# Eigenvectors of a tridiagonal matrix: the polynomial recurrence in eight spans side by side

## The chip, the cores and the metric

The kernel runs on one core of one Trainium2 chip, as one program. The metric is the device time of one execution in microseconds (us), lower is better; a figure for a kernel is the median of several runs. Durations of single instructions come from one profiled execution. The engines are TensorE (PE; PEld is its weight load), VectorE (DVE), ScalarE (ACT), GpSimd (POOL) and the queue engine SyncE (SP). All data is float32 and every tile spans 128 partitions.

## The reference, cut to what matters

Four graph layers with residuals and layer norms are applied to x (128 batches, 128 nodes, 128 features). The second layer needs all eigenvectors of the normalised Laplacian of the 128-node graph:

```python
deg = jnp.sum(A, axis=0) + jnp.sum(A, axis=1) - jnp.diagonal(A)
d_inv_sqrt = jnp.where(deg > 0, jax.lax.rsqrt(deg), 0.0)
L_norm = d_inv_sqrt[:, None] * (jnp.diag(deg) - A) * d_inv_sqrt[None, :]
_, U = jnp.linalg.eigh(L_norm)
agg = jnp.einsum('mn,bnd->bmd', U.T, features)
h = jax.nn.relu(agg @ W1 + b1)
out = h @ W2 + b2
return jnp.einsum('nm,bmd->bnd', U, out)
```

The other three layers use the graph without an eigendecomposition (the first one with short LSTMs over the nodes).

## The kernel before, in words

The program is a row of blocks, each closed by a barrier of all engines: the graph's matrices, the reduction of the Laplacian to a tridiagonal matrix (`reduction_stage`, `bands_stage`), the first layer with the search for the eigenvalues woven into VectorE's idle time (`layer0_stage` with the class `Multisection`), the eigenvectors (`vectors_stage`, L727 to L938), and then the second, third and fourth layers. The change touches `vectors_stage` alone.

At its start each of the 128 partitions holds one eigenvalue, and all rows of the tridiagonal matrix are in every partition (`T.dB`, `T.eB`). VectorE makes `X` (diagonal minus eigenvalue, scaled; 128 places in two directions, from the top and from the bottom) and `ee` (the squared couplings in both directions), L802 to L809. Then come the characteristic polynomials of the leading parts, by the recurrence p(i+2) = X(i) p(i+1) - ee(i) p(i), both directions at once. The tile `poly` keeps them in eight spans (`SPANS`) of 16 places (`LENGTH`), with two places carried over; at a span's end they are divided by a size, so that they neither overflow nor vanish.

One of the 128 steps is one `couple` (L814, the product of ee and p(i), two elements) and two `grow` (L819, one fused multiply and subtract of one element for each direction, the X value being a per-partition scalar). Four short instructions in the last steps of a span take its size and reciprocal, and one (L849) scales into the next span. L854 adds 1e-27 everywhere, L855 takes the reciprocals of all 288 values, and L856 and L857 give pivots and their reciprocals. What follows (L861 to L932) finds the place of the smallest twist residual, forms the vector by scans, norms it and sets its sign; TensorE then turns it and multiplies by the reduction's orthogonal matrix (L784 to L787), and two copies (L937, L938) end the block.

Order on VectorE is kept by one semaphore: `done` lets an instruction count it up when it has ended, `own(n)` waits for the count n, and `link` does both, so that the next instruction starts only when this one has ended. GpSimd sets twelve constants at the block's start, for which VectorE waits (`set_up`), and takes the inverse root of the squared norm (L779). The next layer's block begins with the loads of its weights and with the statistics of the layer norm on VectorE (L1018).

Rows of the search (L651 to L720) are quoted below, since they are short instructions of similar shape: there `term`, `coupled` and the polynomials have 64 elements (two directions, 32 grid points), and GpSimd counts sign agreements (L609) beside it.

Of the kernel before, what the change touches and what calls it, by code (L numbers as in the profile page):

```python
# [5 lines left out]
P = 128  # L6
ALU = mybir.AluOpType
ACT = mybir.ActivationFunctionType
F32 = mybir.dt.float32
AX_X = mybir.AxisListType.X  # L10
# [177 lines left out]
class Links:  # L188
# [6 lines left out]
    def done(self, ins):  # L195
        self.n += 1
        ins.then_inc(self.sem, 1)
        return self.n
# [528 lines left out]
def vectors_stage(nc, c, T, basis, basisT):  # L727
    with ExitStack() as ctx:
        t = Tools(nc, ctx, "vectors")
# [7 lines left out]
        LENGTH = 16  # L737
        SPANS = P // LENGTH
        scaled_e = t.sb("off_diagonal_scaled", [P, P + 1])
        ee = t.sb("both_off_squared", [P, P, 2])  # L740
        X = t.sb("shifted_diagonals", [P, P, 2])
        poly = t.sb("polynomials", [P, SPANS, LENGTH + 2, 2])
        inverse = t.sb("inverse_polynomials", [P, SPANS, LENGTH + 2, 2])
        coupled = t.sb("coupled_terms", [P, 2, 2])
        size = t.sb("sizes", [P, 3, 2])
        D = t.sb("pivots", [P, SPANS, LENGTH, 2])
        R = t.sb("pivot_reciprocals", [P, SPANS, LENGTH, 2])
        rising = t.sb("factors_before_twist", [P, P + 1])
# [6 lines left out]
        set_up = t.sem("merge_weights_set")  # L755
# [6 lines left out]
        links = Links(t.sem("chain"))  # L762
# [4 lines left out]
        @block.gpsimd  # L767
        def _(pool):

            for n, w in enumerate((1.0, 8.0, 1.0, 64.0, 1.0, 8.0, 1.0)):  # L770
                nc.gpsimd.memset(weights[:, n:n + 1], w).then_inc(set_up, 1)
            nc.gpsimd.iota(order[:], pattern=[[-1, P]], base=P, channel_multiplier=0,
                           allow_small_or_imprecise_dtypes=True).then_inc(set_up, 1)
            nc.gpsimd.memset(rising[:, 0:1], 0.0).then_inc(set_up, 1)
            nc.gpsimd.memset(falling[:, P:P + 1], 0.0).then_inc(set_up, 1)
            nc.gpsimd.memset(poly[:, 0, 0, :], 0.0).then_inc(set_up, 1)
            nc.gpsimd.memset(poly[:, 0, 1, :], 1.0).then_inc(set_up, 1)
            pool.wait_ge(norm2_ready, 1)
            nc.gpsimd.tensor_tensor(RN, NN, c["neg_half"][:, 0:1], ALU.pow).then_inc(root_ready, 1)  # L779

# [9 lines left out]
        def _(dve):  # L790
            V = nc.vector
            done = links.done

            def own(value):

                dve.wait_ge(links.sem, value)

            def link(ins):
                own(done(ins))

            dve.wait_ge(set_up, 12)
            done(V.tensor_scalar(CNT, T.spacing[:], 0.5 * (GRID + 1), T.start[:], ALU.mult, ALU.add))  # L802
            done(V.tensor_scalar(scaled_e[:], eB[:], T.factor[:], None, ALU.mult))
            link(V.reciprocal(W, T.factor[:]))
# [3 lines left out]
            done(V.tensor_tensor(ee[:, :, 0], scaled_e[:, 0:P], scaled_e[:, 0:P], ALU.mult))  # L808
            link(V.tensor_tensor(ee[:, :, 1], scaled_e[:, P:0:-1], scaled_e[:, P:0:-1], ALU.mult))  # L809

            def couple(i):

                q, j = divmod(i, LENGTH)
                return V.tensor_tensor(coupled[:, i % 2, :], poly[:, q, j, :], ee[:, i, :], ALU.mult)  # L814

            def grow(i, way):

                q, j = divmod(i, LENGTH)
                return V.scalar_tensor_tensor(poly[:, q, j + 2, way:way + 1], poly[:, q, j + 1, way:way + 1],  # L819
                                              X[:, i, way:way + 1], coupled[:, i % 2, way:way + 1],  # L820
                                              ALU.mult, ALU.subtract)

            link(couple(0))
            for i in range(P):
                q, j = divmod(i, LENGTH)

                own(links.n - 1)
                done(grow(i, 0))
                if j < LENGTH - 1:
                    own(links.n - 1)  # L830
                    done(couple(i + 1))
                own(links.n - 1)
                done(grow(i, 1))
                if q < SPANS - 1:

                    if j == LENGTH - 6:
                        done(V.scalar_tensor_tensor(size[:, 0, :], poly[:, q, j, :], -1.0, poly[:, q, j, :],
                                                    ALU.mult, ALU.max))
                    if j == LENGTH - 5:
                        done(V.scalar_tensor_tensor(size[:, 1, :], poly[:, q, j, :], -1.0, poly[:, q, j, :],  # L840
                                                    ALU.mult, ALU.max))
                    if j == LENGTH - 4:
                        done(V.scalar_tensor_tensor(size[:, 2, :], size[:, 0, :], 1e-30, size[:, 1, :],
                                                    ALU.add, ALU.add))
                    if j == LENGTH - 3:
                        done(V.reciprocal(size[:, 2, :], size[:, 2, :]))
                    if j == LENGTH - 1:
                        own(links.n)
                        link(V.tensor_tensor(poly[:, q + 1, 0:2, :], poly[:, q, LENGTH:LENGTH + 2, :],  # L849
                                             size[:, 2, :].unsqueeze(1).to_broadcast([P, 2, 2]), ALU.mult))  # L850
                        link(couple(i + 1))
            own(links.n)

            link(V.tensor_scalar(poly[:], poly[:], 1e-27, None, ALU.add))  # L854
            link(V.reciprocal(inverse[:], poly[:]))  # L855
            done(V.tensor_tensor(D[:], poly[:, :, 2:, :], inverse[:, :, 1:LENGTH + 1, :], ALU.mult))  # L856
            link(V.tensor_tensor(R[:], poly[:, :, 1:LENGTH + 1, :], inverse[:, :, 2:, :], ALU.mult))  # L857
# [1352 lines left out]
```

## Time and profile before

| | us |
|---|---|
| median of 3 runs (lowest to highest) | 2315.14 (2311.68 to 2315.72) |
| the profiled execution's time | 2313.83 |
| its span | 2312.1 |
| VectorE busy in the span | 1455.3 (63%) |
| TensorE busy in the span | 1805.4 (78%) |
| the block of the eigenvectors: VectorE's first instruction / last copy | 1347.68 / 1426.78 |

The span is what the profiler saw of the execution from first to last instruction; the time is a little longer. Busy time is the time in which an engine had at least one instruction running; instructions that overlap are counted once. Positions in the trace are given in us from the span's start.

### The profile page before, as it was taken

How to read it: one execution, taken by the hardware profiler on the slowest of the kernel's cores; microseconds unless marked ns; L12 is line 12 of the kernel's file. 1: busy time of each engine (PE TensorE's matmuls, PEld its weight loads, DVE VectorE, ACT ScalarE, POOL GpSimd, SP SyncE). 2: the span in 40 equal slices, each digit the busy share in tenths (PEclk: the TensorE clock that was granted, in tenths of full speed). 3: DMA queues.
4: the chain of work that ended last, by engine and by line, in shares of the span. 5: the costliest groups of instructions: out<-in, count | busy, mean ns of one | idle time of the engine just before them, and what ended most of it. 6: DMA issues, size and time to landing. Idle time of an engine off the chain costs nothing. (4 is left out here: it accounts for less than half of the span.)

```text
span 2312.1 us, 27252 instructions
## 1 busy us (share of the span) xinstructions
PE 1805.4 (78%) x7726; PEld 1236.7 (53%) x7726; DVE 1455.3 (63%) x6371; ACT 1227.2 (53%) x3035; POOL 275.7 (12%) x263
## 2 busy tenths in 40 slices
PE   3555455569889989988898810988876999999999
PEld 2444444446565646564655510655533677776776
DVE  7999999647877787787878797666655122111220
ACT  3444444456566565756676501777775444444442
POOL 1000000011310221121212201221200000000000
PEclk9999999979999999999999965999987999999999
DMA  3000000010000000000000000000022000000000
GB/s 151 1 1 1 1 1 1 1 42 0 1 1 1 1 0 1 1 1 1 1 1 1 1 0 6 37 37 37 37 84 81 10 19 19 19 10 19 19 19 19
DMA packets 14198, 39.39 MB, mean 17 GB/s; under 512 B 2784, under 2 KB 5216, under 8 KB 13664
## 3 DMA queue, kind: packets, MB, share of 16 engines
q1 hardware_dynamic: 14048, 37.65, 4.5%
q8 instruction: 63, 1.03, 0.2%
q14 instruction: 87, 0.71, 0.1%
HBM read 20.86 MB, written 16.78 MB: 16 GB/s over the span
## 5 line engine op out<-in xcount | busy, mean ns | idle before, releaser
L1321 ACT ACTIVATE layer_gates<-layer_bank,layer_gate_bias 128x256 f32<-128x256 f32 (+2 forms) x624 | 330.6, 557 | 127.2 <-PE layer_bank L1257 116.8
L1257 PE MATMUL layer_bank<-layer_state,layer_w_hh 128*128 128x256 f32 (+2 forms) x768 | 272.4, 436 | 0.0
L1048 ACT ACTIVATE layer_normed<-network_x,layer_norm_shift,layer_norm_scale 128x128 f32<-128x128 f32 x400 | 165.5, 480 | 128.7 <-DVE layer_norm_shift L1040 128.7
L2003 PE MATMUL layer_bank<-layer_mixed,layer_w 128*128 128x512 f32 x512 | 223.5, 592 | 0.0
L1255 PE MATMUL layer_bank<-layer_nodes_by_two,layer_w_ih 128*128 128x512 f32 x416 | 194.7, 602 | 8.3 <-DVE layer_nodes_by_two L1416 4.9
L303 PE MATMUL reduction_ps_x<-reduction_spread 128*128 128x128 f32 (+62 forms) x252 | 87.2, 444 | 135.8 <-DVE reduction_spread L392 131.9
L1257 PEld LDWEIGHTS layer_bank<-layer_state,layer_w_hh 128*128 128x128 f32 x768 | 145.3, 189 | 67.2 <-issue 30.6
L1034 POOL TENSOR_TENSOR layer_norm_scale<-layer_norm_variance,constant_neg_half 128x8 f32<-128x8 f32 x52 | 92.5, 1779 | 629.7 <-DVE layer_norm_variance L1029 629.7
L1255 PE MATMUL layer_bank<-layer_nodes_by_three,layer_w_ih 128*128 128x336 f32 x352 | 134.7, 482 | 31.7 <-DVE layer_nodes_by_three L1424 26.6
L2003 PEld LDWEIGHTS layer_bank<-layer_mixed,layer_w 128*128 128x128 f32 x512 | 95.5, 190 | 111.4 <-issue 111.4
L2120 DVE COPY layer_last<-layer_bank 128x512 f32<-128x512 f32 x32 | 22.1, 690 | 210.6 <-PE layer_bank L2014 210.6
L1255 PE MATMUL layer_bank<-layer_nodes_by_four,layer_w_ih 128*128 128x256 f32 x480 | 139.8, 385 | 17.9 <-DVE layer_nodes_by_four L1439 8.6
L308 PE MATMUL reduction_ps_av_rows<-graph_lap,reflectors_columns 128*128 128x127 f32 (+62 forms) x252 | 87.0, 443 | 76.6 <-DVE reflectors_columns L363 76.6
L2107 DVE TENSOR_TENSOR network_x<-network_x,layer_back_bank 128x512 f32<-128x512 f32 x32 | 21.3, 685 | 198.5 <-PE layer_back_bank L1959 198.5
L303 PEld LDWEIGHTS reduction_ps_x<-reduction_spread 128*128 128x128 f32 x252 | 63.3, 312 | 146.8 <-DVE reduction_spread L392 142.6
L2065 ACT ACTIVATE layer_hidden<-layer_bank 128x512 f32<-128x512 f32 x128 | 75.5, 595 | 119.9 <-PE layer_bank L2003 119.9
L1255 PEld LDWEIGHTS layer_bank<-layer_nodes_by_two,layer_w_ih 128*128 128x128 f32 x416 | 76.7, 191 | 112.9 <-issue 74.0
L1325 ACT ACTIVATE layer_cell_tanh<-layer_cell 128x256 f32<-128x256 f32 (+2 forms) x176 | 90.0, 512 | 87.5 <-DVE layer_cell L1410 58.4
L2014 PEld LDWEIGHTS layer_bank<-layer_w,layer_hidden 128*128 128x128 f32 x1024 | 116.9, 192 | 4.3 <-issue 4.3
L2014 PE MATMUL layer_bank<-layer_w,layer_hidden 128*128 128x128 f32 x1024 | 118.1, 275 | 0.0
L308 PEld LDWEIGHTS reduction_ps_av_rows<-graph_lap,reflectors_columns 128*128 128x128 f32 x252 | 63.1, 311 | 100.6 <-DVE reflectors_columns L363 100.6
L1255 PEld LDWEIGHTS layer_bank<-layer_nodes_by_four,layer_w_ih 128*128 128x128 f32 x480 | 88.7, 190 | 40.5 <-DVE layer_nodes_by_four L1439 13.5
(375 smaller groups left out, 3822.1 us busy)
## 6 DMA issues: line engine op xcount, KB each, us to landing
x_kept<-network_x SPq DMA_DIRECT2D x16, 512.0 KB, 2.6
network_x<-x_kept SPq DMA_DIRECT2D x16, 512.0 KB, 3.5
result<-network_x SPq DMA_DIRECT2D x32, 256.0 KB, 2.0
layer_w_ih<-in_w_ihT SPq DMA_DIRECT2D x1, 1024.0 KB, 4.9
layer_w_hh<-in_w_hhT SPq DMA_DIRECT2D x1, 1024.0 KB, 7.0
layer_w<-in_l_w SPq DMA_DIRECT2D x1, 512.0 KB, 4.3
layer_w<-in_l_w SPq DMA_DIRECT2D x1, 256.0 KB, 4.1
layer_wg<-in_wg SPq DMA_DIRECT2D x2, 64.0 KB, 5.9
```

The costliest lines, as they stand in the source:

```text
L303: MM(ps_x[:, 0:1 + n], spread[:, first:first + 1].to_broadcast([P, P]), spread[:, first:1 + P], start=True, stop=True).then_inc(spread_rea ...
L308: MM(av_rows[:, 0:n], v.to_broadcast([P, P]), lap[:, first:], start=True, stop=True).then_inc(product_ready, 1)
L1034: self.rooted[s].done(self.nc.gpsimd.tensor_tensor(self.scale[s][:], self.variance[s][:], self.c["neg_half"][:], ALU.pow), "root")
L1048: ins = self.nc.scalar.activation(out[:, b, :], x[:, b, :], ACT.Relu, bias=self.shift[s][:, b:b + 1], scale=self.scale[s][:, b:b + 1])
L1255: mm = MM(out, w_ih[:, p - 1, q * P:(q + 1) * P], x, start=True, stop=(j == 0))
L1257: mm = MM(out, w_hh[:, p - 1, q * P:(q + 1) * P], state[s][:, 0:columns_of(p)], start=False, stop=True)
L1321: activated[s].done(A(gate[s][:, q, 0:n], tile(s, ("gate", *step, q))[:, 0:n], ACT.Tanh if q == 2 else ACT.Sigmoid, bias=bias[:, k:k + 1]) ...
L1325: activated[s].done(A(tanh[s][:, 0:n], cell[s][:, 0:n], ACT.Tanh), ("tanh", *step))
L2003: mm = MM(to[:], w2[:, k, m * P:(m + 1) * P], T2[s][:, k, :, :], start=(k == 0), stop=(k == 1))
L2014: mm = MM(to[:, b * P:(b + 1) * P], R[s][:, m, b, :], w3[:, m, :], start=(m == 0), stop=(m == 3))
L2065: activated[s].done(A(R[s][:, m, :, :], as_graphs(tile(s, ("lin2", h, m))[:]), ACT.Relu), ("relu2", h, m))
L2120: combined[s].done(V.tensor_copy(V3[s][:], as_graphs(tile(s, ("lin3", h))[:])), ("copy3", h))
```

## The change

Every span of 16 places gets two solutions of the recurrence, one that starts from (1, 0) and one that starts from (0, 1), in the tile `pair` (place, kind of solution, span, direction). As neither depends on the span before, one instruction serves all eight spans, both solutions and both directions, 32 elements; 16 steps are left instead of 128. In a step `term` = X p(i+1) replaces the fused form (X is no longer one scalar for the instruction), and the subtraction of `coupled` stands behind it.

The two last places of each span's solutions are a 2x2 matrix, `across`, scaled by the sum of its magnitudes. The values with which each span really starts, `entry`, follow from span to span by a 2x2 product, with a scale taken from the entry's own size on the way. `poly` is then the sum of the two solutions times the two entry values, over all 288 places, and the constant 1e-27 is added in the same instruction. GpSimd sets four halves of `pair`'s first two places and the first entry's two values: sixteen constants in all. From the reciprocal of `poly` on, nothing is changed.

```diff
--- before.py
+++ after.py
@@ -741,8 +741,17 @@
         X = t.sb("shifted_diagonals", [P, P, 2])
         poly = t.sb("polynomials", [P, SPANS, LENGTH + 2, 2])
         inverse = t.sb("inverse_polynomials", [P, SPANS, LENGTH + 2, 2])
-        coupled = t.sb("coupled_terms", [P, 2, 2])
-        size = t.sb("sizes", [P, 3, 2])
+        pair = t.sb("span_solutions", [P, LENGTH + 2, 2, SPANS, 2])
+        coupled = t.sb("coupled_terms", [P, 2, 2, SPANS, 2])
+        term = t.sb("next_term", [P, 2, SPANS, 2])
+        magnitude = t.sb("span_magnitudes", [P, 2, 2, SPANS, 2])
+        span_scale = t.sb("span_scales", [P, SPANS, 2])
+        across = t.sb("transfers", [P, 2, 2, SPANS, 2])
+        entry = t.sb("span_entries", [P, SPANS, 2, 2])
+        scaled_entry = t.sb("scaled_entry", [P, 2, 2])
+        product = t.sb("transfer_products", [P, 2, 2, 2])
+        size = t.sb("entry_sizes", [P, 2, 2])
+        entry_scale = t.sb("entry_scales", [P, 2, 2])
         D = t.sb("pivots", [P, SPANS, LENGTH, 2])
         R = t.sb("pivot_reciprocals", [P, SPANS, LENGTH, 2])
         rising = t.sb("factors_before_twist", [P, P + 1])
@@ -773,8 +782,10 @@
                            allow_small_or_imprecise_dtypes=True).then_inc(set_up, 1)
             nc.gpsimd.memset(rising[:, 0:1], 0.0).then_inc(set_up, 1)
             nc.gpsimd.memset(falling[:, P:P + 1], 0.0).then_inc(set_up, 1)
-            nc.gpsimd.memset(poly[:, 0, 0, :], 0.0).then_inc(set_up, 1)
-            nc.gpsimd.memset(poly[:, 0, 1, :], 1.0).then_inc(set_up, 1)
+            for n in range(2):
+                for kind in range(2):
+                    nc.gpsimd.memset(pair[:, n, kind], float(n == kind)).then_inc(set_up, 1)
+                nc.gpsimd.memset(entry[:, 0, n, :], float(n)).then_inc(set_up, 1)
             pool.wait_ge(norm2_ready, 1)
             nc.gpsimd.tensor_tensor(RN, NN, c["neg_half"][:, 0:1], ALU.pow).then_inc(root_ready, 1)
 
@@ -798,7 +809,7 @@
             def link(ins):
                 own(done(ins))
 
-            dve.wait_ge(set_up, 12)
+            dve.wait_ge(set_up, 16)
             done(V.tensor_scalar(CNT, T.spacing[:], 0.5 * (GRID + 1), T.start[:], ALU.mult, ALU.add))
             done(V.tensor_scalar(scaled_e[:], eB[:], T.factor[:], None, ALU.mult))
             link(V.reciprocal(W, T.factor[:]))
@@ -808,50 +819,63 @@
             done(V.tensor_tensor(ee[:, :, 0], scaled_e[:, 0:P], scaled_e[:, 0:P], ALU.mult))
             link(V.tensor_tensor(ee[:, :, 1], scaled_e[:, P:0:-1], scaled_e[:, P:0:-1], ALU.mult))
 
-            def couple(i):
-
-                q, j = divmod(i, LENGTH)
-                return V.tensor_tensor(coupled[:, i % 2, :], poly[:, q, j, :], ee[:, i, :], ALU.mult)
-
-            def grow(i, way):
-
-                q, j = divmod(i, LENGTH)
-                return V.scalar_tensor_tensor(poly[:, q, j + 2, way:way + 1], poly[:, q, j + 1, way:way + 1],
-                                              X[:, i, way:way + 1], coupled[:, i % 2, way:way + 1],
-                                              ALU.mult, ALU.subtract)
-
-            link(couple(0))
-            for i in range(P):
-                q, j = divmod(i, LENGTH)
-
-                own(links.n - 1)
-                done(grow(i, 0))
+            def of_step(v, j):
+
+                return v[:, j::LENGTH, :].unsqueeze(1).to_broadcast([P, 2, SPANS, 2])
+
+            def couple(j):
+                return done(V.tensor_tensor(coupled[:, j % 2], pair[:, j], of_step(ee, j), ALU.mult))
+
+            first_coupled = couple(0)
+            grown = first_coupled
+            for j in range(LENGTH):
+                own(grown)
+                multiplied = done(V.tensor_tensor(term[:], pair[:, j + 1], of_step(X, j), ALU.mult))
                 if j < LENGTH - 1:
-                    own(links.n - 1)
-                    done(couple(i + 1))
-                own(links.n - 1)
-                done(grow(i, 1))
-                if q < SPANS - 1:
-
-                    if j == LENGTH - 6:
-                        done(V.scalar_tensor_tensor(size[:, 0, :], poly[:, q, j, :], -1.0, poly[:, q, j, :],
-                                                    ALU.mult, ALU.max))
-                    if j == LENGTH - 5:
-                        done(V.scalar_tensor_tensor(size[:, 1, :], poly[:, q, j, :], -1.0, poly[:, q, j, :],
-                                                    ALU.mult, ALU.max))
-                    if j == LENGTH - 4:
-                        done(V.scalar_tensor_tensor(size[:, 2, :], size[:, 0, :], 1e-30, size[:, 1, :],
-                                                    ALU.add, ALU.add))
-                    if j == LENGTH - 3:
-                        done(V.reciprocal(size[:, 2, :], size[:, 2, :]))
-                    if j == LENGTH - 1:
-                        own(links.n)
-                        link(V.tensor_tensor(poly[:, q + 1, 0:2, :], poly[:, q, LENGTH:LENGTH + 2, :],
-                                             size[:, 2, :].unsqueeze(1).to_broadcast([P, 2, 2]), ALU.mult))
-                        link(couple(i + 1))
-            own(links.n)
-
-            link(V.tensor_scalar(poly[:], poly[:], 1e-27, None, ALU.add))
+                    couple(j + 1)
+                own(multiplied)
+                grown = done(V.tensor_tensor(pair[:, j + 2], term[:], coupled[:, j % 2], ALU.subtract))
+            own(grown)
+
+            ends = pair[:, LENGTH:LENGTH + 2]
+            link(V.scalar_tensor_tensor(magnitude[:], ends, -1.0, ends, ALU.mult, ALU.max))
+            link(V.tensor_reduce(span_scale[:], magnitude[:].rearrange("p i k q w -> p q w (i k)"), AX_X, ALU.add))
+            link(V.tensor_scalar(span_scale[:], span_scale[:], 1e-30, None, ALU.add))
+            link(V.reciprocal(span_scale[:], span_scale[:]))
+            link(V.tensor_tensor(across[:].rearrange("p i k q w -> p (i k) (q w)"),
+                                 ends.rearrange("p i k q w -> p (i k) (q w)"),
+                                 span_scale[:].rearrange("p q w -> p (q w)").unsqueeze(1)
+                                 .to_broadcast([P, 4, 2 * SPANS]), ALU.mult))
+
+            link(V.tensor_copy(entry[:, 1], across[:, :, 1, 0, :]))
+            for q in range(1, SPANS - 1):
+                at = entry[:, q]
+                if q > 1:
+                    link(V.tensor_tensor(scaled_entry[:], at,
+                                         entry_scale[:, (q - 1) % 2].unsqueeze(1).to_broadcast([P, 2, 2]), ALU.mult))
+                    at = scaled_entry[:]
+                done(V.tensor_tensor(product[:], across[:, :, :, q, :],
+                                     at.unsqueeze(1).to_broadcast([P, 2, 2, 2]), ALU.mult))
+                multiplied = links.n
+                if q < SPANS - 2:
+                    taken = done(V.scalar_tensor_tensor(size[:], entry[:, q], -1.0, entry[:, q], ALU.mult, ALU.max))
+                own(multiplied)
+                grown = done(V.tensor_tensor(entry[:, q + 1], product[:, :, 0, :], product[:, :, 1, :], ALU.add))
+                if q < SPANS - 2:
+                    own(taken)
+                    link(V.scalar_tensor_tensor(entry_scale[:, q % 2], size[:, 0, :], 1e-30, size[:, 1, :],
+                                                ALU.add, ALU.add))
+                    done(V.reciprocal(entry_scale[:, q % 2], entry_scale[:, q % 2]))
+                own(links.n)
+
+            def along(n):
+
+                return entry[:, :, n, :].unsqueeze(2).to_broadcast([P, SPANS, LENGTH + 2, 2])
+
+            of_span = pair[:].rearrange("p j k q w -> p k q j w")
+            done(V.tensor_tensor(poly[:], of_span[:, 0], along(0), ALU.mult))
+            link(V.tensor_tensor(inverse[:], of_span[:, 1], along(1), ALU.mult))
+            link(V.scalar_tensor_tensor(poly[:], poly[:], 1e-27, inverse[:], ALU.add, ALU.add))
             link(V.reciprocal(inverse[:], poly[:]))
             done(V.tensor_tensor(D[:], poly[:, :, 2:, :], inverse[:, :, 1:LENGTH + 1, :], ALU.mult))
             link(V.tensor_tensor(R[:], poly[:, :, 1:LENGTH + 1, :], inverse[:, :, 2:, :], ALU.mult))
```

## Rows read from the trace of the kernel before

**Rows 1.** Windows: length, busy us (instructions) of each engine, granted TensorE clock, DMA.

```profile
1347.00:1349.50 2.50, 0.00 (x0) 0.00 (x0) 1.75 (x8) 0.00 (x0) 0.59 (x12) 0.50 0.01 3
1349.50:1405.30 55.80, 0.00 (x0) 0.00 (x0) 54.94 (x420) 0.00 (x0) 0.00 (x0) 0.50 0.00 0
```

**Rows 2.** Timeline around the block: start, us, what, and idle time before it.

```profile
1347.51 0.10 POOL L776 MEMSET vectors_polynomials<- 128x2 f32 x1
...
1347.55 0.10 POOL L777 MEMSET vectors_polynomials<- 128x2 f32 x1
...
1347.68 0.21 DVE L802 TENSOR_SCALAR vectors_scalars<-tridiagonal_grid_spacing,ridiagonal_bracket_start 128x1 f32<-128x1 f32 x1 [0.91 <-POOL vectors_polynomials L777]
...
1419.19 0.58 POOL L779 TENSOR_TENSOR vectors_scalars<-vectors_scalars,constant_neg_half 128x1 f32<-128x1 f32 x1 [71.54 <-DVE vectors_scalars L905]
...
1424.33 0.18 PEld L784 LDWEIGHTS vectors_ps_z<-constant_ident,vectors_vectorsT 128*128 128x128 f32 x1 [84.90 <-DVE vectors_vectorsT L932]
...
1433.84 0.29 DVE L1018 BATCH_NORM_STATS2 layer_norm_stats<-network_x 128x6 f32<-128x128 f32 x1 [6.77 <-issue]
```

**Rows 3.** Groups by form in 1344 to 1442 us, VectorE.

```profile
L819 DVE SCALAR_TENSOR_TENSOR vectors_polynomials<-vectors_polynomials,ectors_shifted_diagonals,vectors_coupled_terms 128x1 f32<-128x1 f32 x256 | 47.2, 217 | 0.3
L814 DVE TENSOR_TENSOR vectors_coupled_terms<-vectors_polynomials,vectors_both_off_squared 128x2 f32<-128x2 f32 x128 | 19.7, 154 | 0.3
```

**Rows 4.** Timeline of VectorE: begin, one step and end of the old recurrence.

```profile
1349.55 0.16 DVE L814 TENSOR_TENSOR vectors_coupled_terms<-vectors_polynomials,vectors_both_off_squared 128x2 f32<-128x2 f32 x1
...
1350.26 0.15 DVE L814 TENSOR_TENSOR vectors_coupled_terms<-vectors_polynomials,vectors_both_off_squared 128x2 f32<-128x2 f32 x1
...
1350.65 0.15 DVE L814 TENSOR_TENSOR vectors_coupled_terms<-vectors_polynomials,vectors_both_off_squared 128x2 f32<-128x2 f32 x1
...
1405.32 0.31 DVE L854 TENSOR_SCALAR vectors_polynomials<-vectors_polynomials 128x288 f32<-128x288 f32 x1
...
1405.67 1.95 DVE L855 RECIPROCAL tors_inverse_polynomials<-vectors_polynomials 128x288 f32<-128x288 f32 x1
```

**Rows 5.** Timeline of VectorE: linked instructions of 32 elements and a permuted reduction.

```profile
1339.17 0.19 DVE L699 TENSOR_TENSOR multisection_ends<-multisection_polynomials 128x32 f32<-128x32 f32 x1
...
1340.28 0.19 DVE L705 TENSOR_TENSOR multisection_ends<-multisection_ends 128x32 f32<-128x32 f32 x1
...
1340.51 1.86 DVE L713 TENSOR_REDUCE multisection_ends<-section_agreement_counts 128x32 f32<-128x1024 f32 x1
```

**Rows 6.** Timeline, 64 elements in the search, VectorE and GpSimd.

```profile
1317.65 0.23 DVE L657 TENSOR_TENSOR multisection_polynomials<-multisection_next_term,ultisection_coupled_term 128x64 f32<-128x64 f32 x1
...
1317.79 0.22 DVE L670 TENSOR_TENSOR ultisection_coupled_term<-multisection_polynomials,tridiagonal_couplings 128x64 f32<-128x64 f32 x1
...
1321.36 0.23 DVE L679 SCALAR_TENSOR_TENSOR multisection_next_term<-multisection_polynomials 128x64 f32<-128x64 f32 x1
...
1321.60 3.88 POOL L609 TENSOR_SCALAR multisection_signs<-multisection_polynomials 128x1088 f32<-128x1088 f32 x1
...
1321.62 1.15 DVE L680 SCALAR_TENSOR_TENSOR multisection_next_term<-multisection_polynomials,multisection_next_term 128x64 f32<-128x64 f32 x1
...
1323.29 0.55 DVE L683 RECIPROCAL multisection_next_term<-multisection_next_term 128x64 f32<-128x64 f32 x1
...
1323.88 0.23 DVE L686 TENSOR_TENSOR multisection_polynomials<-multisection_polynomials,multisection_next_term 128x64 f32<-128x64 f32 x1
```

**Rows 7.** Timeline of VectorE: two linked instructions of seven elements.

```profile
1420.74 0.17 DVE L914 TENSOR_TENSOR vectors_cuts<-vectors_cuts,agonal_off_diagonal_rows 128x7 f32<-128x7 f32 x1
1420.94 0.17 DVE L915 SCALAR_TENSOR_TENSOR vectors_cuts<-vectors_cuts 128x7 f32<-128x7 f32 x1
```

**Rows 8.** Timeline of VectorE behind the recurrence.

```profile
1407.65 0.42 DVE L856 TENSOR_TENSOR vectors_pivots<-vectors_polynomials,tors_inverse_polynomials 128x256 f32<-128x256 f32 x1
1407.99 0.42 DVE L857 TENSOR_TENSOR ectors_pivot_reciprocals<-vectors_polynomials,tors_inverse_polynomials 128x256 f32<-128x256 f32 x1
1408.45 0.29 DVE L861 SCALAR_TENSOR_TENSOR ors_factors_before_twist<-tors_off_diagonal_scaled,ectors_pivot_reciprocals 128x128 f32<-128x128 f32 x1
```

## The prediction

> **What bounds the kernel now.** The program is a row of blocks, one after the other, so what a change in one block is worth is read from that block alone. I first asked for the busy time of every engine by stretches [rows 1]. Between 1347.0 and 1405.3 us VectorE has the work, with a few short memsets of GpSimd at the beginning: in the 55.8 us from 1349.5 to 1405.3 it is busy for 54.94 us with 420 instructions, and TensorE and ScalarE show 0.00. The reader is to see that "DVE 63%" over the span hides a stretch where its share is 98% and nothing runs beside it. Then I read the starts and the idle times around the block [rows 2]. GpSimd's last memset ends at 1347.65 and VectorE starts at 1347.68, so the block's begin is set by the memsets (0.91 us of waiting). At the other end TensorE had waited 84.90 us for VectorE's last scaling, and GpSimd 71.54 us for the squared norm. Everything that VectorE saves in between moves the end of the block by as much, since every other engine has long been standing there.
>
> What VectorE does there is short instructions in a chain [rows 3]: 256 updates of one element (217 ns each) and 128 products of two elements (154 ns). One element needs about one nanosecond, so these are nearly all fixed cost; the time goes by the number of instructions and links, not by data. The starts [rows 4] give the price of the part that is replaced, three instructions from 1350.26 to 1350.65 for one of 128 steps and from the first coupling product at 1349.55 to the large reciprocal at 1405.67, 56.12 us. After that point the diff changes nothing.
>
> **The change part by part.** All durations are of the profiled execution (2313.83 us, span 2312.1); its time is 1.3 us under the median of the three runs shown, 2315.14, and I carry the difference over to that median.
>
> *Price of a link.* A linked instruction starts when the one before has ended and its semaphore is seen. For 32 elements [rows 5] five links from L699 to L705 take 1340.28 - 1339.17 = 1.11 us, 0.222 us each (0.19 busy, 0.035 between). For 64 elements [rows 6] L679 to L680 is 0.26. For seven elements [rows 7] 0.20. So a link is about 0.19 us plus 1.04 ns per element. An instruction that waits for nothing recent overlaps its predecessor: L670 started 0.14 us after L657, which ran 0.23 [rows 6]; 64 elements are 0.067 of that, leaving 0.07 us plus the elements.
>
> *Removed*: 420 instructions, 56.12 us.
>
> *Added, the recurrence.* The eight spans, two solutions and two directions make 32 elements in one instruction, and there are 16 steps. In a step the product and the subtraction are linked, 2 x 0.222; the next coupling product is issued between them. It may start 0.10 us after the product and the subtraction 0.10 us after it, 0.21 in all, so it just fits under the first link; if that cover were gone it would cost its own link, 15 x 0.22 = 3.3 us. With the first coupling 0.22 + 32 x 0.222 = 7.3 us.
>
> *Added, scaling of the transfers*: magnitude of 64 elements 0.26, reduction of 64 into 16 about 0.28, add 0.21, reciprocal of 16, product of 64 0.26. The reciprocal of 64 took 0.55 us [rows 6] and thus (0.55 - 0.15)/64 = 6.2 ns per element; 16 of them are 0.10 + 0.15 + 0.04 = 0.29. Sum 1.3 us.
>
> *Added, joining*: a copy of four elements, 0.20. Then six spans one after the other, all of two to eight elements. The first has product 0.20, entry add 0.08 until the next may start, sum of sizes 0.20, reciprocal 0.20: 0.68. The next four have a linked scaling ahead, 0.88 each. The last has scaling, product and add, 0.60. With the copy 0.20 + 0.68 + 3.52 + 0.60 = 5.0 us. The magnitudes (`size`) are issued under the product and cost nothing; uncovered they would be 5 x 0.20 = 1.0.
>
> *Added, recombination*: two products and an add of 288 elements in place of one add. L856 to L857 is 0.34 for 256 elements unlinked, and L857 needs 0.42 + 0.04 [rows 8]; for 288 these are 0.37 and 0.49. So 0.37 + 0.49 + 0.49 = 1.35 us, where the old add took 0.35 (already in the 56.12).
>
> New sum: 7.3 + 1.3 + 5.0 + 1.35 = 14.95 us in 89 instructions (1 + 47 + 5 + 33 + 3). Against 56.12 that is 41.2 us less.
>
> *Memsets.* GpSimd gets 16 constants to set instead of 12. Its last ones start 0.03 to 0.04 us apart (L776 to L777, [rows 2]), the four more cost 0.15 us, in full, since VectorE waits for them. They cannot gain. Net 41.0 us.
>
> *Behind the block.* VectorE stands still for 6.77 us before its first statistics of the next layer at 1433.84 [rows 2]; a block's end, memsets and the weights' loads lie in it, which are issued after the block has ended and so shift as a whole. TensorE's granted clock is 0.50, its lower level (1.2 GHz), already from 1347.0 [rows 1], so a shorter idle time does not keep it up; what the clock needs to rise again is the same work as before. I take zero here, with 1.5 us either way, since three runs of one kernel lie 4 us apart.
>
> *A rule weighed against the trace.* [Rows 6] show L670 starting inside L657, and [rows 3] that 256 x 217 + 128 x 154 ns = 75.3 us of instructions went into a stretch of 55.8. The Trainium skill (VectorE: DVE Perf Modes, The DRAIN you can't avoid) states that the next operation does not start until the pipe is empty and that leaving out semaphores does not help. By its (N+151)/0.96 for a float32 tensor-tensor operation an instruction of 32 elements has 191 ns, an estimate that agrees with the 0.19 of L705, but with nothing overlapped 48 of them would be 9.2 us, not 7.3, and the result about 2 us later. On this point the trace disagrees; the same page, in its section on two Vector instructions with no wait between them, has one that is not held starting earlier.
>
> **What is unknown.** No row has these operand shapes: runs of two elements 128 bytes apart, and broadcasts over an outer dimension. Nearest below: L705, contiguous, 1.04 ns per element. Nearest above: L713, a reduction over a permuted view, 1.86 us for 1024 elements [rows 5], which is (1.86 - 0.15)/1024 = 1.67 ns per element. I take 1.04, since L670 [rows 6] with its broadcast coupling and L861 [rows 8], which reads every second element, are at it. The upper end: 48 x 32 + 3 x 288 + some 300 = 2,700 elements x 0.63 ns = 1.7 us.
>
> **Rivals.**
> 1. *Spaced operands are slow*, as L713: 1.7 us more, 2275.8. For it: the one row with wide strides; against: L861, which steps over every second element at full rate.
> 2. *The coupling product is not hidden*: its link comes into each step, 3.3 us more, 2277.4. For it: cover and cost differ by only 0.01 us. Against: the removed loop issued such products inside its chain at (1350.65 - 1350.26)/3 = 0.13 us a slot [rows 4]. The rule above is of this kind.
> 3. *Time given back behind the block*: the next layer starts at other phases of clock and loads, some 3 us later or earlier, 2271 or 2277. For it: the spread of the runs. Against: all engines stand still at the block's end.
> 4. *Slower.* VectorE is held up by GpSimd. L680 took 1.15 us for 64 elements where its like took 0.23, and it began 0.02 us after GpSimd's sign pass [rows 6]: 0.92 us of hold. Were all 89 instructions held so, it would be 82 us more, 2356. It decides from 0.46 us an instruction on. Against: GpSimd has no work in this stretch but its memsets [rows 1] and waits 71.54 us [rows 2]. With no GpSimd work there is nothing to hold it.
> 5. *The chain shortens and the time does not*, another engine ending last: TensorE's 84.90 us of waiting would have to be short of 41. It is not.
>
> **How the numbers follow.** Forecast 0.80: 2315.14 - 41.0 = 2274.1 us (profiled execution about 2272.8), 1.8% less. Rival 1 has 0.08, rival 2 0.04, rival 3 0.06, rivals 4 and 5 0.01 each. Downwards the sum has little room: each link was taken at its row, and 0.5 us at most could be missing, so the lower bound is the spread of the runs, 2270. Upwards rivals 1 and 2 and the upper side of 3 end at 2277.4; together 1.7 + 3.3 would be 2279.1, and with the spread 2280. Range 2270 to 2280. Within 0.2% (4.6 us, what a measurement here tells from no change) only rival 5 and milder holds of rival 4 fall, 0.01; slower 0.01; faster 0.98.
>
> **What the profile after would show.** The stretch from the first coupling product to the 288-element reciprocal about 15 us, with 89 instructions; steps of 0.44 us, each with three instructions of about 0.19; the joining steps 0.88 apart; L854's successor three instructions of about 0.45; GpSimd idle meanwhile; the reciprocal, the scans and the gap ahead of the next layer as before. I would be wrong if steps take 0.55 or more (rival 1 or 2, told apart by durations as against starts), if an instruction of the recurrence lasts far over 0.25, or if the stretches behind the block change by more than 3 us.

## The result and the profile after

The changed kernel takes 2272.24 us (2270.58 to 2274.19, four runs) against 2314.29, a ratio of 0.982 (95% interval 0.9803 to 0.9837). Timed again in more rounds it was 2272.06 against 2313.31, ratio 0.9822 (0.9809 to 0.9835): 41.3 us less. The profiled execution has a span of 2272.5 us.

The windows of the block after: up to the recurrence, from its first coupling product to just before the large reciprocal, and then from the start of the next layer's first matrix product to the start of its last (columns as in [rows 1]).

```profile
1349.30:1351.20 1.90, 0.00 (x0) 0.00 (x0) 1.76 (x8) 0.00 (x0) 0.04 (x2) 0.50 0.02 4
1351.20:1366.28 15.08, 0.00 (x0) 0.00 (x0) 13.60 (x90) 0.00 (x0) 0.00 (x0) 0.50 0.00 0
1402.50:1652.50 250.00, 219.60 (x1023) 142.33 (x1024) 159.87 (x758) 195.25 (x423) 52.40 (x32) 0.93 0.09 34
```

The stretch of 56.12 us with 420 instructions is now 15.06 us with 89 (the window counts one more, the end of the instruction before). The timeline of VectorE shows one step, then where each part begins; it answers to [rows 4] and [rows 2]:

```profile
1349.37 0.21 DVE L813 TENSOR_SCALAR vectors_scalars<-tridiagonal_grid_spacing,ridiagonal_bracket_start 128x1 f32<-128x1 f32 x1 [1.09 <-POOL vectors_span_entries L788]
...
1351.24 0.19 DVE L827 TENSOR_TENSOR vectors_coupled_terms<-vectors_span_solutions,vectors_both_off_squared 128x32 f32<-128x32 f32 x1
...
1351.92 0.19 DVE L833 TENSOR_TENSOR vectors_next_term<-vectors_span_solutions,ectors_shifted_diagonals 128x32 f32<-128x32 f32 x1
1352.03 0.18 DVE L827 TENSOR_TENSOR vectors_coupled_terms<-vectors_span_solutions,vectors_both_off_squared 128x32 f32<-128x32 f32 x1
1352.14 0.19 DVE L837 TENSOR_TENSOR vectors_span_solutions<-vectors_next_term,vectors_coupled_terms 128x32 f32<-128x32 f32 x1
1352.37 0.19 DVE L833 TENSOR_TENSOR vectors_next_term<-vectors_span_solutions,ectors_shifted_diagonals 128x32 f32<-128x32 f32 x1
...
1358.70 0.23 DVE L841 SCALAR_TENSOR_TENSOR vectors_span_magnitudes<-vectors_span_solutions 128x64 f32<-128x64 f32 x1
1358.96 0.26 DVE L842 TENSOR_REDUCE vectors_span_scales<-vectors_span_magnitudes 128x16 f32<-128x64 f32 x1
...
1360.01 0.17 DVE L850 COPY vectors_span_entries<-vectors_transfers 128x4 f32<-128x4 f32 x1
...
1364.95 0.46 DVE L876 TENSOR_TENSOR vectors_polynomials<-vectors_span_solutions,vectors_span_entries 128x288 f32<-128x288 f32 x1
...
1366.30 1.95 DVE L879 RECIPROCAL tors_inverse_polynomials<-vectors_polynomials 128x288 f32<-128x288 f32 x1
...
1394.13 0.29 DVE L1042 BATCH_NORM_STATS2 layer_norm_stats<-network_x 128x6 f32<-128x128 f32 x1 [6.43 <-issue]
```

A step is 0.45 us, and its three instructions begin 0.11 us apart: the coupling product (L827) starts at 1352.03 while the product before it runs, until 1352.11, and ends at 1352.21 under the subtraction, which starts 0.03 us behind the product's end as if nothing lay between. The differences of the starts are the parts: recurrence 7.46 us, scaling 1.31, joining 4.94, recombination 1.35.

### The profile page after: what moved, and what is told of

It reads as the page before. It is cut to its first block and busy times, and to the rows that moved or that the text cites. A ratio compares the mean times of both kernels' runs of the same rounds, so it can differ in the third digit from the quotient of the medians.

```text
span 2272.5 us, 26917 instructions
## 1 busy us (share of the span) xinstructions
PE 1802.8 (79%) x7726; PEld 1234.4 (54%) x7726; DVE 1413.6 (62%) x6040; ACT 1228.7 (54%) x3035; POOL 276.1 (12%) x267
## 5 line engine op out<-in xcount | busy, mean ns | idle before, releaser
L1279 PEld LDWEIGHTS layer_bank<-layer_nodes_by_three,layer_w_ih 128*128 128x128 f32 x352 | 67.9, 199 | 80.1 <-DVE layer_nodes_by_three L1448 36.1
```

The lines of the kernel that those rows point to most:

```text
L1279: mm = MM(out, w_ih[:, p - 1, q * P:(q + 1) * P], x, start=True, stop=(j == 0))
```

## The experiments

"Stretch" is always from the first coupling product to the large reciprocal. The changed kernel is the base except in the fourth. The first six were run once each with a profile, so their stretches are read; their times stand in the table behind the last experiment. Line numbers in the rows are those of each experiment's own kernel, so one instruction can have another number in another fence.

**The coupling product linked behind the subtraction.**

```diff
-                if j < LENGTH - 1:
-                    couple(j + 1)
                 own(multiplied)
                 grown = done(V.tensor_tensor(pair[:, j + 2], term[:], coupled[:, j % 2], ALU.subtract))
+                if j < LENGTH - 1:
+                    own(grown)
+                    grown = couple(j + 1)
```

> The changed kernel, with the next coupling product issued behind the subtraction and linked, so that nothing of it lies under another instruction. Theory (time goes by links, and the coupling product is hidden under the first link of a step): 15 more links of 0.22 us, steps of 0.67 us instead of 0.45, the stretch from the first coupling product to the large reciprocal 18.4 us instead of 15.1, the program 3.3 us more. Rival (VectorE empties its pipe after each instruction, so the order hides nothing): steps and stretch stay as they are, 15.1 us.

Measured: 18.45 us (1347.96 to 1366.41), 3.39 more. The same instructions of the same length, now 0.23 us apart:

```profile
1350.22 0.19 DVE L833 TENSOR_TENSOR vectors_next_term<-vectors_span_solutions,ectors_shifted_diagonals 128x32 f32<-128x32 f32 x1
1350.45 0.19 DVE L835 TENSOR_TENSOR vectors_span_solutions<-vectors_next_term,vectors_coupled_terms 128x32 f32<-128x32 f32 x1
1350.68 0.19 DVE L827 TENSOR_TENSOR vectors_coupled_terms<-vectors_span_solutions,vectors_both_off_squared 128x32 f32<-128x32 f32 x1
```

So overlap on VectorE is real and worth 3.39/15 = 0.23 us an instruction here. The rule of the Trainium skill that the prediction weighed, that leaving semaphores out does not help (VectorE: DVE Perf Modes, The DRAIN you can't avoid), does not hold for instructions of this size.

**Sixteen spans of 8 places, and four of 32.** One number each; the second has `LENGTH = 32`.

```diff
-        LENGTH = 16
+        LENGTH = 8
```

> Sixteen spans of 8 places instead of eight of 16. Theory (about 0.19 us a link plus 1.04 ns an element): 8 steps of 0.52 us (64 elements an instruction) and a first product, 4.4; scaling of the transfers 1.6; joining fourteen spans 0.20 + 0.67 + 12 x 0.87 + 0.60 = 11.9; recombination of 320 elements 1.45. The stretch is 19.4 us, 4.3 more than with 16 places. Rival (the steps are what costs, and joining is small work on two to eight elements): half the steps save 3.4 us, the stretch is 11 to 12 us.

> Four spans of 32 places. Theory of links: 32 steps of 0.41 us (16 elements an instruction) and a first product 13.3; scaling 1.1; joining 0.20 + 0.67 + 0.60 = 1.5; recombination of 272 elements 1.3. The stretch is 17.2 us, 2.1 more than with 16 places. Rival (time by elements: the same number of elements is multiplied in all, and the joining is shorter): 15.1 - 3.5 = 11.6 us. As only the length of the spans differs, the rest of the program stays.

Measured: 19.46 us (1347.51 to 1366.97) with 8 places, 17.52 us (1347.16 to 1364.68) with 32. With 8, the recurrence fell to 4.48 us but the joining rose to 11.87; with 32 they were 13.61 and 1.47. The group of the product X p(i+1) with 8, 16 and 32 places, one fence each, shows what its duration does with the number of elements:

```profile
L833 DVE TENSOR_TENSOR vectors_next_term<-vectors_span_solutions,ectors_shifted_diagonals 128x64 f32<-128x64 f32 x8 | 1.8, 225 | 0.3
```

```profile
L833 DVE TENSOR_TENSOR vectors_next_term<-vectors_span_solutions,ectors_shifted_diagonals 128x32 f32<-128x32 f32 x16 | 3.1, 192 | 0.5
```

```profile
L833 DVE TENSOR_TENSOR vectors_next_term<-vectors_span_solutions,ectors_shifted_diagonals 128x16 f32<-128x16 f32 x32 | 5.6, 175 | 1.1
```

Four times the elements cost 50 ns. Both rivals (fewer steps pay, fewer joins pay) fall: links are what is counted, in the changed kernel a step 0.45 us and a span joined 0.87, and of the three lengths 16 places give the shortest stretch.

**The old order, one span after the other, in the change's form of step.** On the kernel before:

```diff
-                own(links.n - 1)
-                done(grow(i, 0))
+                own(links.n)
+                multiplied = done(multiply(i))
                 if j < LENGTH - 1:
-                    own(links.n - 1)
                     done(couple(i + 1))
-                own(links.n - 1)
-                done(grow(i, 1))
+                own(multiplied)
+                done(subtract(i))
```

Here `multiply` is a tensor product and `subtract` a tensor difference, each of two elements, both directions at once; their definitions are left out of the cut.

> The kernel before, one span after the other, with one part of the change alone: the two fused updates of one element for each direction are replaced by a product and a subtraction for both directions, as the change has them. Theory (the gain comes from eight spans in one instruction, not from the form of the step): 128 steps of two links of 0.19 us, 49.2, and 5 for the sizes, scalings and the last add; the stretch is 54 to 55 us, 1 to 2 under the 56.1 of the kernel before. Rival (the fused instruction with its per-partition scalar was what made the steps slow): most of the 41 us is gained here already, a stretch under 35 us.

Measured: 56.26 us (1348.21 to 1404.47). This is a miss of the expectation, 54 to 55 us. The form of the step gives nothing at all, not even the 1 to 2 us I allowed it: a step is 0.39 us as before, and I had the spans' ends too cheap (56.26 - 128 x 0.39 leaves 6.3 us for them, not 5). So the whole 41 us come from the eight spans in one instruction.

**GpSimd at work beside the recurrence.**

```diff
...
+            nc.gpsimd.memset(spare[:, 0], 1.0).then_inc(beside, 1)
+            for n in range(6):
+                pool.wait_ge(beside, n + 1)
+                nc.gpsimd.tensor_tensor(spare[:, 1], spare[:, 0], spare[:, 0], ALU.mult).then_inc(beside, 1)
```

(The tile `spare` and the semaphore `beside` are declared further up.)

> The changed kernel, with work for GpSimd beside the recurrence that the result does not use: one memset and six chained products of 1024 elements on spare tiles, about 2.5 us each by the search's own rows. Theory (GpSimd's tensor-tensor instructions hold VectorE's instructions with two operands until they end, as rows of the search show: 2.57 us for one that takes 0.42): one or two instructions of VectorE get through for each of the six, so the stretch from the first coupling product to the large reciprocal grows by 12 to 15 us, to 27 to 30 us, and single instructions last 2 us and more. Rival (the holds in the search come from something else, for instance from the semaphores there): stretch 15.1 us, no instruction of the recurrence over 0.25 us.

Measured: stretch 20.0 us (1354.01 to 1374.01), 4.9 more, where 12 to 15 were expected. Half of GpSimd's work lay ahead of it, beside VectorE's eight first instructions: from the block's first VectorE instruction (1347.00) the reciprocal came after 27.01 us instead of 16.93, 10.1 more. The timeline of both engines:

```profile
1347.13 0.80 DVE L820 TENSOR_SCALAR tors_off_diagonal_scaled<-agonal_off_diagonal_rows,tridiagonal_factor 128x129 f32<-128x129 f32 x1
...
1347.93 11.86 POOL L794 TENSOR_TENSOR vectors_spare<-vectors_spare 128x1024 f32<-128x1024 f32 x6
...
1349.83 2.05 DVE L824 TENSOR_SCALAR ectors_shifted_diagonals<-ridiagonal_diagonal_rows,vectors_scalars,tridiagonal_factor 128x128 f32<-128x128 f32 x1
...
1354.01 1.83 DVE L833 TENSOR_TENSOR vectors_coupled_terms<-vectors_span_solutions,vectors_both_off_squared 128x32 f32<-128x32 f32 x1
1355.88 0.19 DVE L839 TENSOR_TENSOR vectors_next_term<-vectors_span_solutions,ectors_shifted_diagonals 128x32 f32<-128x32 f32 x1
1355.99 1.88 DVE L833 TENSOR_TENSOR vectors_coupled_terms<-vectors_span_solutions,vectors_both_off_squared 128x32 f32<-128x32 f32 x1
1357.80 0.18 DVE L843 TENSOR_TENSOR vectors_span_solutions<-vectors_next_term,vectors_coupled_terms 128x32 f32<-128x32 f32 x1
1358.01 1.83 DVE L839 TENSOR_TENSOR vectors_next_term<-vectors_span_solutions,ectors_shifted_diagonals 128x32 f32<-128x32 f32 x1
```

One instruction of VectorE is held for nearly the whole of each of the six (1.89 us each), mostly for some 1.7 us, and at most one passes at a seam. The mechanism of my slower rival exists, but its price goes by GpSimd's instructions, not by VectorE's. GpSimd's memset of 1024 elements held one as well: L820 took 0.80 us instead of 0.28, so that of the 10.1 us some 9.6 belong to the six products. The Trainium skill (GPSIMD Engine Reference, Specifications) names this contention for VectorE instructions with two SBUF inputs and for those in a mode that uses both of VectorE's ports. For the first the trace agrees: 1.83 us for one that takes 0.19. For the second no row tells the mode, but instructions with one tensor input were held too (L824, 2.05 us instead of 0.34).

**Entries scaled at two places only.**

```diff
-                if q > 1:
+                if q in (3, 5):
...
-                if q < SPANS - 2:
+                if q in (2, 4):
                     taken = done(V.scalar_tensor_tensor(size[:], entry[:, q], -1.0, entry[:, q], ALU.mult, ALU.max))
```

(The sum and the reciprocal behind them stand under the same condition.)

> The changed kernel with the entries scaled only ahead of the fourth and sixth joining product instead of ahead of each from the second: of the joining's 33 instructions 14 are left out (three scalings with their size, sum and reciprocal, one size, sum and reciprocal being left over at each of two places). Theory of links: a joining step without scaling is product and add, 0.40 us, one that takes the size 0.67, one that scales 0.60; with the copy 0.20 + 0.40 + 0.67 + 0.60 + 0.67 + 0.60 + 0.40 = 3.5 us instead of 4.9, the stretch 13.6 us. Rival (the size and its reciprocal are hidden beside the products already): 0.6 us less at most, 14.5 us.

Measured: 13.62 us (1346.82 to 1360.44), the joining 3.52 instead of 4.94. The sum of the sizes and its reciprocal (L866, L868) were on the chain, as the prediction had priced them, and not beside it. The joining has 21 instructions here, so twelve were left out and not the fourteen of the expectation; its sum of seven terms is right without that count.

**The next block's first layer norm ahead of its wait for the weights.** VectorE's side; ScalarE's is the same.

```diff
-            dve.wait_ge(loaded, 5 * 16)
             for s in S:
                 norm.take_moments(dve, 0, s, group_of(X, 0, s))
             for s in S:
                 norm.take_shift(dve, 0, s)
+            dve.wait_ge(loaded, 5 * 16)
             iterations(dve, work)
```

> The changed kernel; VectorE and ScalarE of the block behind the eigenvectors take the first layer norm, which reads only x, before they wait for that block's weights. It tests what the 6.4 us of standing still ahead of that block are. Theory (the loads of the weights, issued after the barrier, are what VectorE waits for): the first statistics begin 4 to 5 us earlier, the first matrix products as well, and the program takes about 4.5 us less than the changed kernel, 2268 us. Rival (barrier and memsets of GpSimd fill the gap, or TensorE, which still waits for the weights, ends last): less than 1 us is gained, 2272 us.

Measured: 2264.87 us (2258.75 to 2265.87), ratio to the kernel before 0.9792 (0.9778 to 0.9807). VectorE's first statistics come 2.10 us behind its last copy instead of 6.72, TensorE's first product 10.45 instead of 15.13. So the wait for the loads was most of the gap: VectorE stands still for 1.81 us instead of 6.43. But the program gained 7.2 us against the 2272.1 of the changed kernel, not 4.5. The window from the first to the last matrix product of the second layer, and below it, behind the next expectation, the same with all three edits:

```profile
1396.50:1642.80 246.30, 215.95 (x1023) 141.39 (x1024) 159.15 (x758) 195.20 (x423) 52.39 (x32) 0.94 0.09 35
```

**All three edits**, the third being VectorE's wait for the constants moved from before its first instruction to before its first coupling product.

> Three edits on the changed kernel: the entries scaled at two places, the first layer norm of the next block ahead of the wait for its weights, and VectorE's wait for GpSimd's constants moved behind its first eight instructions, which read none of them. Theory: 1.4 us, about 4.5 us and about 0.8 us less, 6.7 together, near 2265.5 us, ratio to the kernel before 0.979. Rival (the gap ahead of the next block is not the loads): about 2270 us, ratio 0.981.

```profile
1394.20:1644.10 249.90, 219.50 (x1023) 142.22 (x1024) 159.87 (x758) 195.26 (x423) 52.40 (x32) 0.93 0.09 34
```

Measured: 2265.16 us (2260.18 to 2265.87), ratio 0.9796 (0.9782 to 0.9809), no better than the second edit alone, although the stretch was 13.63 us, VectorE waited 0.33 us at the block's begin instead of 1.09, and the layer's first product came 2.2 us earlier (1394.24 against 1396.48). The layer itself took 249.9 us, as in the changed kernel (250.0) and in the kernel before (249.7), where with the second edit alone it had taken 246.3; the granted clock is 0.93 against 0.94. Against the changed kernel, whose layer is as long, the three edits give 6.9 us where 6.7 were expected.

**The same with 2.3 us of delay.**

```diff
+            for _ in range(12):
+                link(V.tensor_scalar(GM, CNT, 1.0, None, ALU.mult))
             first_coupled = couple(0)
```

> The kernel with the three edits (entries scaled at two places, layer norm ahead of the wait, later wait for the constants), and before its first coupling product twelve linked instructions of one element that serve nothing, 12 x 0.19 = 2.3 us, so that the next block's first matrix product comes at about 1396.5 us again instead of 1394.2. Theory (the second layer's 246.3 or 249.9 us go by where its begin falls against the steps of TensorE's granted clock, not by what an edit computes): the layer takes 246.3 us again and the program is no slower than without the delay, about 2265 us. Rival (the three edits together lengthen the layer, or chance from run to run): the layer takes 249.9 us and the delay is paid in full, 2267.5 us.

Measured: 2265.32 us (2263.86 to 2266.57), ratio 0.9791 (0.9778 to 0.9804). The delay costs nothing in the program's time; it is 2.25 us long in the trace, the layer begins at 1397.6 and takes 246.1. That is 3.3 us later than without the delay, and the other 1.0 us is no edit's: the block itself began that much later in this execution (1348.18 against 1347.15). The clock's rise came later by about as much (0.80 in the layer's first 8 us against 0.65, so some 3.2 us behind the first product instead of 5.6): against the rise the delay moved the layer's begin by 2.4 us.

```profile
1397.60:1643.70 246.10, 215.75 (x1024) 141.15 (x1024) 159.14 (x758) 195.24 (x423) 52.40 (x32) 0.95 0.09 35
```

What differs at the layer's begin is how long its first products wait for the clock to rise from the lower level (0.50, 1.2 GHz) to the full one (2.4 GHz). With the first product at 1394.2 (first fence, all three edits) and at 1396.5 (second, the second edit alone) the rise lies in the same microsecond of the span, so it comes 5.6 us behind the first product in one and 3.4 us in the other.

```profile
1394.20:1399.20 5.00, 4.96 (x23) 4.99 (x24) 3.31 (x30) 4.09 (x10) 2.56 (x2) 0.50 0.00 0
1399.20:1400.20 1.00, 1.00 (x8) 1.00 (x7) 0.00 (x0) 0.46 (x1) 0.71 (x1) 0.69 0.00 0
```

```profile
1396.50:1399.20 2.70, 2.70 (x13) 2.70 (x14) 2.44 (x20) 2.70 (x8) 1.64 (x1) 0.50 0.00 0
1399.20:1400.20 1.00, 1.00 (x8) 1.00 (x8) 0.60 (x9) 0.77 (x3) 0.00 (x0) 0.65 0.00 0
```

The stretch from 41 to 47 us behind the first product, of the same two in the same order, shows a consequence: in the long layer the clock is at the lower level for part of it, in the short one it is not.

```profile
1435.20:1441.20 6.00, 4.46 (x7) 1.94 (x8) 4.20 (x32) 3.07 (x7) 3.28 (x2) 0.72 0.08 31
```

```profile
1437.50:1443.50 6.00, 5.55 (x13) 2.40 (x14) 4.24 (x23) 3.77 (x7) 3.01 (x2) 1.00 0.02 4
```

All twelve profiled executions fall into these two kinds and none lies between:

| profiled execution | its time, us | stretch, us | granted clock in the layer's first 8 us | from 41 to 47 us | first to last product, us |
|---|---|---|---|---|---|
| kernel before | 2313.83 | 56.12 | 0.66 | 0.72 | 249.7 |
| old order by products | 2311.60 | 56.26 | 0.68 | 0.72 | 249.6 |
| changed kernel | 2274.19 | 15.06 | 0.64 | 0.72 | 250.0 |
| changed kernel, again | 2271.16 | 15.05 | 0.65 | 0.72 | 249.8 |
| coupling linked | 2274.53 | 18.45 | 0.64 | 0.72 | 250.0 |
| 8 places | 2276.89 | 19.46 | 0.74 | 0.72 | 250.4 |
| GpSimd beside | 2284.80 | 20.00 | 0.65 | 0.72 | 250.0 |
| all three edits | 2265.87 | 13.63 | 0.65 | 0.72 | 249.9 |
| 32 places | 2270.00 | 17.52 | 0.80 | 1.00 | 246.2 |
| two scalings | 2266.39 | 13.62 | 0.78 | 1.00 | 246.4 |
| layer norm ahead of the wait | 2265.45 | 15.02 | 0.79 | 1.00 | 246.3 |
| three edits and the delay | 2266.57 | 13.66 | 0.80 | 1.00 | 246.1 |

So the layer's length goes with how soon behind its first product the clock rises: 3.2 to 3.5 us in the short ones, 4.2 to 5.8 in the long ones (worked out from the fourth column), and the delay moved one kernel from one kind to the other. Why the clock falls between 41 and 47 us in the one kind and not in the other is not shown, and executions without a profile may fall otherwise. The 32 places show what this does to a judgement by time: their single run is faster than the changed kernel's median, although their stretch is 2.5 us longer.

The changed kernel, in more rounds:

> The changed kernel as it is, timed against the kernel before in more rounds. Theory (the block is 41 us shorter and nothing else changes): 41 us less with up to 3.5 us either way for the clock's steps behind the block, a ratio of 0.981 to 0.984. Rival (part of the 42 us of the first measurement came from elsewhere): under 37 us.

Measured as told at the top; the profile of this execution has the stretch at 15.05 us and the layer at 249.8.

## Why the prediction was right

*The chain of links.* Right in mechanism and size. Forecast against measured: recurrence 7.3 and 7.46, scaling 1.3 and 1.31, joining 5.0 and 4.94, recombination 1.35 and 1.35; together 14.95 and 15.06. What confirms the terms beyond the sum are the experiments in which they move apart: 18.4 forecast and 18.45 with the product linked, 19.4 and 19.46 with 8 places, 17.2 and 17.52 with 32, 13.6 and 13.62 with two scalings. Two forecasts of a stretch missed: that of the old order by products, 54 to 55 against 56.26, and that with GpSimd at work, 27 to 30 against 20.0, because half of GpSimd's work lay ahead of the recurrence.

*The coupling product hidden.* Right, with 0.01 us to spare as worked out; laid bare it costs 3.39 us where the prediction had 3.3. Rival 2 falls.

*Spaced operands.* L876 reads the solutions through a permuted view and took 0.46 us for 288 elements, full rate; rival 1 falls. Only the reduction L842 costs more, as L713 did (1.67 ns per element): 0.26 us for 64 elements here and 0.37 for 128 with 8 places, 1.7 ns per element more. It is not reductions as such: L890, one result from 128 elements in a row, takes 0.29 us. L713 and L842 both read a permuted view and give several results, and these two were not told apart.

*The memsets.* 0.15 forecast, 0.18 measured (1.09 us of waiting instead of 0.91).

*Nothing given back behind the block.* Right in this pair, but in part by luck: from VectorE's last copy to the end 885.09 us against 885.32, the gap ahead of the next layer 6.43 against 6.77. What I allowed for rival 3 without a mechanism, 3 us either way, has one: the second layer takes 246 or 250 us, as the table shows. The prediction took the clock's rise as the same work in both kernels; in this pair it was (0.66 and 0.64 in the first 8 us), because both fell among the eight long ones, and nothing in its argument said that they would.

*The slower rival.* Rightly set aside, since GpSimd was idle, but wrongly priced: not 0.92 us for every instruction of VectorE, but about 1.7 for every one of GpSimd's. To eat 41 us it would have taken some 24 such instructions, about 48 us of GpSimd's work by the six that took 11.86 (an estimate).

The forecast of 2274.1 us was 1.9 above the first median. Part of that is the start: it went down from 2315.14, the median of three runs, and with the fourth run that median is 2314.29. The medians differ by 42.05 us, in more rounds by 41.3, but the two profiled executions only by 39.6: the stretch is 41.06 shorter, the memsets cost 0.18, 0.23 are gained behind the last copy, and 1.5 are lost ahead of the block, where both kernels do the same work. In the twelve profiled executions VectorE's first instruction of the block comes anywhere from 1344.96 to 1349.37 us, so a microsecond or two of any such difference is no edit's.

## What to carry to other kernels

Where an engine alone runs a chain of tiny instructions, price the chain by its links, here 0.19 us plus 1.04 ns per element, and widen the instructions until the serial part that remains (here the joining, 0.87 us a span) costs as much as the steps that were saved. Look at which instruction of each step can lie under a link and which scalings the range really needs. After a gain of a few microseconds, do not judge it by the program's time alone: here a later layer took 3.5 us more or less by how soon behind its begin the clock rose, so read the edited stretch in the trace. And look at what the next block waits for: here that was worth 4.7 us, where the further edit of the chain gave 1.4.

## What the runs showed of the hardware that was not expected

The second layer, with the same instructions, lasts 246.1 to 246.4 us in four profiled executions and 249.6 to 250.4 us in eight, and 2.3 us of delay ahead of it switched it from the longer to the shorter. The clock's rise stayed at 1399.8 to 1399.9 us while the first product moved from 1396.5 to 1394.2. The falls of the clock inside the layer differ with it (0.72 against 1.00 from 41 to 47 us behind the first product, mean of the layer 0.93 against 0.94 and 0.95). That they are the whole cause of the 3.5 us is likely but not shown, as they were not followed through the layer.
